# Layer normalisations of batches two to eight as ScalarE activations with scale and bias

**Profile.** How to read it: one execution, slowest core, us unless ns; L and a number is a source line. 1 busy time by engine, 2 the same in 40 slices (tenths; PEclk the granted TensorE clock), 3 DMA queues, 4 the chain that set the end, 5 groups by cost and what they waited for, 6 DMA issues and landing times. The chain is left out here.

```text
span 1218.5 us, 19967 instructions
## 1 busy us (share of the span) xinstructions
PE 1120.3 (92%) x7000; PEld 986.9 (81%) x7000; DVE 846.8 (69%) x1955; ACT 679.7 (56%) x1436; POOL 819.4 (67%) x894
## 2 busy tenths in 40 slices
PE   3899999999999999999999989038999999999997
PEld 2788889888888888888888874027999999999996
DVE  4688897897887987987988855864555554554433
ACT  3566666666666566666666654005455554654542
POOL 3897898897897887987987841034474664754535
PEclk9899999999999999999999999558999999999999
DMA  5000100100100200101100003311442433524223
GB/s 194 1 19 1 44 27 1 44 27 2 44 27 1 71 1 9 62 1 35 36 1 36 18 1 109 109 39 42 113 124 33 124 75 70 135 36 105 28 25 35
DMA packets 42212, 58.10 MB, mean 48 GB/s; under 512 B 8897, under 2 KB 34945, under 8 KB 41985
## 3 DMA queue, kind: packets, MB, share of 16 engines
q0 software_dynamic: 13824, 21.24, 9.9%
q1 hardware_dynamic: 28288, 35.58, 8.7%
HBM read 35.71 MB, written 16.91 MB: 43 GB/s over the span
## 5 line engine op out<-in xcount | busy, mean ns | idle before, releaser
L270 ACT ACTIVATE prob<-prob,row_min 128x512 f32<-128x512 f32 (+3 forms) x256 | 142.0, 557 | 130.2 <-DVE row_min L406 130.2
L1145 DVE TENSOR_TENSOR hT_lo<-hid,hT_hi 128x512 fp32r<-128x512 f32 x124 | 86.5, 697 | 171.5 <-ACT hT_hi L1301 158.6
L1298 ACT ACTIVATE hid<-up,b_e 128x512 f32<-128x512 f32 x128 | 88.0, 687 | 157.4 <-PE up L1407 145.0
L883 POOL DMA_INDIRECT x<-routed_rows,tokens x64 | 84.9, 1326 | 107.5 <-DVE tokens L1139 89.7
L198 POOL TENSOR_SCALAR prob<-prob,row_inv 128x512 f32<-128x512 f32 (+3 forms) x256 | 134.5, 538 | 12.1 <-DVE row_inv L413 9.3
L206 POOL TENSOR_TENSOR q_sin<-q_sin,rope_t 128x512 f32<-128x512 f32 x64 | 82.2, 1285 | 77.9 <-ACT q_sin L294 77.9
L348 DVE TENSOR_TENSOR pT_lo<-bank,pT_hi 128x384 fp32r<-128x384 f32 (+1 forms) x192 | 108.6, 591 | 16.2 <-ACT pT_hi L252 15.9
L894 POOL TENSOR_SCALAR y<-y,gate 128x256 f32<-128x256 f32 x60 | 32.2, 548 | 128.0 <-issue 127.4
L406 DVE CUSTOM_DVE_ANT_0 prob<-bank,mask_row 128x512 f32<-128x512 f32 (+3 forms) x256 | 114.8, 486 | 2.2 <-PE bank L544 0.2
L903 POOL DMA_INDIRECT out<-y,tokens x60 | 97.1, 1619 | 16.2 <-issue 13.9
L598 PE MATMUL bank<-ident,prob 128*128 128x128 f32 x640 | 101.4, 272 | 0.5 <-DVE pT_lo L348 0.5
(11 more groups left out here) (257 smaller groups left out, 3888.3 us busy)
## 6 DMA issues: line engine op xcount, KB each, us to landing
raw<-in_w SPq DMA_DIRECT2D x16, 1024.0 KB
emb_res<-emb SPq DMA_DIRECT2D x8, 512.0 KB, 3.7
out<-h SPq DMA_DIRECT2D x8, 512.0 KB, 2.9
routed_rows<-x SPq DMA_DIRECT2D x8, 512.0 KB, 3.0
x<-in_wq SPq DMA_DIRECT2D x1, 1024.0 KB, 5.0
x<-in_wk SPq DMA_DIRECT2D x1, 1024.0 KB, 5.2
x<-in_wv SPq DMA_DIRECT2D x1, 1024.0 KB, 7.3
x<-in_wo SPq DMA_DIRECT2D x1, 1024.0 KB, 10.0
```

What stands on the lines that cost most here:

```text
L270: nc.scalar.activation(pr, pr, ACT.Exp, bias=row_min[:, h % 2, k:k + 1], scale=-1.0, accum_out=row_sum[:, h % 2, k:k + 1]).then_inc(s["exp ...
L1145: nc.vector.tensor_tensor(out, in_, hi.bitcast(F32), ALU.subtract)\
L1298: nc.scalar.activation(hid[:, t % 2, :], up_ps[t % 2][:], ACT.Gelu, bias=bias)
```

**Old kernel.**

- time, median of 3 runs: 1213.01 us (1212.61 to 1213.76)
- profiled execution: its own time, and its span: 1220.49 us, 1218.5 us
- TensorE clock granted, mean: 0.968 of full
- busy share of the span: PE, DVE, ACT, POOL: 92%, 69%, 56%, 67%
- 175 to 265 us (attention): PE, DVE, ACT, POOL busy of 90.00 us: 88.89, 77.07, 58.65, 77.11 us
- 90 to 700 us: VectorE's `x2` normalisations, 28 of 128x256: 32.3 us, mean 1192 ns
- 90 to 700 us: VectorE's `xn` normalisations, 28 of 128x256: 25.1 us, mean 935 ns

**Task.**

```python
def _layernorm(x, axis=-1, eps=1e-05):
    m = jnp.mean(x, axis=axis, keepdims=True)
    v = jnp.var(x, axis=axis, keepdims=True)
    return (x - m) / jnp.sqrt(v + eps)

h = take(weight, token_ids)                       # 8 x 512 x 256
h = h + attention(_layernorm(h), w_aq, w_ak, w_av, w_ao)   # rope, causal softmax
h = h + experts(_layernorm(h), Wr, W1, b1, W2, b2)
```

**Patch.** VectorE computes, for each batch, `shift = -mean * rstd` as one operation on 128x4 in slot 6 (`shift2` in slot 4). ScalarE then computes `xn = Identity(rstd * emb + shift)` block by block, behind the swap of slot 7, and `x2` likewise from `h2` behind the swap of slot 5. The eight VectorE operations per batch go. The first batch's `xn` stays on VectorE, and the last batch's `x2` is made elsewhere, as before.

```diff
+            # ScalarE
+            def scaled(out, in_, rstd_of, shift_of, tb):
+                return nc.scalar.activation(out, in_, ACT.Identity, bias=shift_of[:, tb:tb + 1],
+                                            scale=rstd_of[:, tb:tb + 1])
+
+            def normalise(b):
+                after(act, "shift_done", b)
+                after(act, "h2_out", 16 * (b - 1))
+                after(act, "xt_tr", KT * b)
+                for tb in range(TB):
+                    last = scaled(xn[:, tb, :], emb[:, tb, :], rstd, shift, tb)
+                last.then_inc(s["xn_ready"], 1)
+
+            def normalise2(b):
+                after(act, "shift2_done", b + 1)
+                if isinstance(b, int) and b == 0:
+                    act.wait_ge(s["w_lo"], 4)
+                for tb in range(TB):
+                    scaled(x2[:, b * TB + tb, :], h2[:, tb, :], rstd2, shift2, tb)\
+                        .then_inc(s["x2_ready"], 1)
                     if live:
                         swap(b, h)
+                    if h == 5 and not (isinstance(b, int) and b == 0):
+                        normalise2(b - 1)
+                    if len(slots) == H and h == 7:
+                        normalise(b + 1)
                     if ok(h - 1):
                         exp(b, h - 1, 0)
             # VectorE
-            def normalise(b, blocks):
-                after(dve, "rstd_done", b + 1)
-                after(dve, "h2_out", 16 * (b - 1))
-                after(dve, "xt_tr", KT * b)
-                for tb in blocks:
-                    last = nc.vector.tensor_scalar(xn[:, tb, :], emb[:, tb, :], mean_var[:, tb, 0:1],
-                                                   rstd[:, tb:tb + 1], ALU.subtract, ALU.mult)
-                if TB - 1 in blocks:
-                    last.then_inc(s["xn_ready"], 1)
+            def shift_of(b):
+                after(dve, "rstd_done", b + 1)
+                after(dve, "xn_ready", b)
+                nc.vector.scalar_tensor_tensor(shift[:], mean_var[:, :, 0], -1.0, rstd[:],
+                                               ALU.mult, ALU.mult).then_inc(s["shift_done"], 1)
-            def normalise2(b, blocks):
+            def shift2_of(b):
                 after(dve, "rstd2_done", b + 1)
-                for tb in blocks:
-                    nc.vector.tensor_scalar(
-                        x2[:, bass.ds(b * TB + tb, 1), :].rearrange("p o m -> p (o m)"),
-                        h2[:, tb, :], mean_var2[:, tb, 0:1], rstd2[:, tb:tb + 1],
-                        ALU.subtract, ALU.mult).then_inc(s["x2_ready"], 1)
+                after(dve, "x2_ready", TB * b)
+                nc.vector.scalar_tensor_tensor(shift2[:], mean_var2[:, :, 0], -1.0, rstd2[:],
+                                               ALU.mult, ALU.mult).then_inc(s["shift2_done"], 1)
...
-                if h == 4:
-                    normalise2(b - 1, range(2 * half, 2 * half + 2))
...
-                if more and h == 6:
-                    normalise(b + 1, blocks)
...
                         minimum(b, h - 1, 1)
                         minimum(b, h - 1, 2)
+                    if h == 4 and not (isinstance(b, int) and b == 0):
+                        shift2_of(b - 1)
+                    if len(slots) == H and h == 6:
+                        shift_of(b + 1)
                     side_work(b, h, len(slots) == H, 0)
```

More of the change, by code:

```diff
@@ L66, in build_attention @@
         rstd2 = sb("rstd2", [P, TB])
+        shift, shift2 = sb("shift", [P, TB]), sb("shift2", [P, TB])
         xT = [sb(f"xT_{p}", [P, KT, T], F32R) for p in ("hi", "lo")]
@@ L90, in build_attention @@
             out_done r_evac
-            stats2_done aggr2_done var2_eps rstd2_done apart""".split()
+            shift_done shift2_done stats2_done aggr2_done var2_eps rstd2_done apart""".split()
         s = {n: sem(n) for n in names} | shared
@@ L361, in aggregate, with first_normalise @@
                 last.then_inc(s["aggr_done"], 1)
-            def normalise(b, blocks):
-                after(dve, "rstd_done", b + 1)
-                after(dve, "h2_out", 16 * (b - 1))
-                after(dve, "xt_tr", KT * b)
-                for tb in blocks:
+            def first_normalise():
+                after(dve, "rstd_done", 1)
+                for tb in range(TB):
                     last = nc.vector.tensor_scalar(xn[:, tb, :], emb[:, tb, :], mean_var[:, tb, 0:1],
                                                    rstd[:, tb:tb + 1], ALU.subtract, ALU.mult)
-                if TB - 1 in blocks:
-                    last.then_inc(s["xn_ready"], 1)
+                last.then_inc(s["xn_ready"], 1)
+            def shift_of(b):
[3 more added lines that the diff above has]
+                                               ALU.mult, ALU.mult).then_inc(s["shift_done"], 1)
             def xt(b):
@@ L439, in aggregate2 @@
                 last.then_inc(s["aggr2_done"], 1)
-            def normalise2(b, blocks):
+            def shift2_of(b):
                 after(dve, "rstd2_done", b + 1)
-                if isinstance(b, int) and b == 0:
-                    dve.wait_ge(s["w_lo"], 4)
-                for tb in blocks:
-                    nc.vector.tensor_scalar(
-                        x2[:, bass.ds(b * TB + tb, 1), :].rearrange("p o m -> p (o m)"),
-                        h2[:, tb, :], mean_var2[:, tb, 0:1], rstd2[:, tb:tb + 1],
-                        ALU.subtract, ALU.mult).then_inc(s["x2_ready"], 1)
+                after(dve, "x2_ready", TB * b)
+                nc.vector.scalar_tensor_tensor(shift2[:], mean_var2[:, :, 0], -1.0, rstd2[:],
+                                               ALU.mult, ALU.mult).then_inc(s["shift2_done"], 1)
             def layernorm2(b, h, half):
@@ L474, in _ @@
             aggregate(0)
-            normalise(0, range(TB))
+            first_normalise()
             after(dve, "w_hi", 1)
```

**Forecast.** The prediction took TensorE to bound the eight attention batches. From 1213.0 us it subtracted 6.8 us of waits for oT_lo and added 0.3 us, giving 1206.5 us, with a range of 1204.8 to 1210.5 us.

**Outcome.** Run time stayed within half a per cent, down by 0.23%.

The changed kernel takes 1210.11 us (median of 20 runs, 1208.38 to 1211.62) against 1212.45 us for the kernel before (20 runs beside them, 1210.90 to 1214.58): a ratio of 0.9977, 95% interval 0.9972 to 0.9983. It is faster by 2.3 us, where 6.5 were forecast.

The account below looks back on a forecast made before the run.

Parts of the forecast that it names:

- the counted wait: TensorE's seven waits on VectorE's oT_lo between 90 and 700 us, one a batch, 6.8 us together, expected to go.
- TensorE's only waits are the seven for oT_lo, and VectorE's normalisation is their cause: Attention, 90 to 700 us: waits of 6.8 us together, because half the second normalisation, 2.50 us, runs ahead of oT_lo.
- That should remove the whole wait, 7 x 1.0 = about 7 us: With the eight blocks a batch off VectorE, oT_lo follows ScalarE directly and TensorE's wait goes: about 7 us gained.
- the term of 6.8 us: TensorE's seven waits for oT_lo in attention, subtracted in full from the kernel's 1213.0 us.
- VectorE's relief in the first normalisation is on no wait and worth nothing by itself: Taking the first normalisation, 2.30 us a pair, off VectorE touches no wait of TensorE, so it gains nothing by itself.
- Four activations take at most 2.0 us, in a gap of 1.6 in head 8; the gap in x2's head is wider: ScalarE behind the swap: at 0.50 us each, overrun up to 0.4 us in head 8, 2.8 us over seven, little expected.
- the sum had 0.3 us: The loss added to the forecast time, 1213.0 - 6.8 + 0.3, with little delay expected from ScalarE's added activations.
- xn is in time for the transposes: Eighth head: four activations from 271.7 end at 273.7 us at worst, before TensorE's transposes at 274.05.
- The swap of head 8 comes earlier: Eighth head: VectorE's normalisation, 2.30 us from 266.43, had pushed q_cos back; this delay goes, widening ScalarE's gap.
- 0.84 for faster by over 0.2%: Whole kernel: chance 0.84 of faster by over 0.2%, against 0.10 for within 0.2% and 0.06 for slower.
- a delay through ScalarE: Activations overrunning ScalarE's gap push oT_hi, oT_lo and TensorE back, up to 0.4 us each, 7 x 0.4 = 2.8 us.

**Why the prediction was wrong.**

The main cause of the small gain: in batches two to seven GpSimd, not VectorE, set the pace of heads 5 to 8, before and after, and the change took only 0.26 us per batch off GpSimd's work. Two runs show it from both sides. With the x2 normalisation alone moved to ScalarE, which takes the counted wait away from TensorE and leaves GpSimd's stretch as it was (40.76 us for 40.77), the kernel took 1213.06 us against 1213.08. With one GpSimd operation of 1.05 us (the power that makes rstd2) left out of the kernel before, and both normalisations left on VectorE, it took 1205.66 us against 1213.63.

From its q_sin in head 4 (its first operation of that head) to the end of its kT_lo just behind the start of head 8, GpSimd stands idle only before its own gathers, 0.15 to 0.31 us each; one of these gaps is put down to VectorE's mean_var, with the same 0.31 us as another that is put down to nobody. The GpSimd timeline of the kernel before, one batch (in brackets: idle before, and what ended it):

```profile
227.81 1.29 POOL L206 TENSOR_TENSOR q_sin<-q_sin,rope_t 128x512 f32<-128x512 f32 x1 [2.39 <-ACT q_sin L294]
...
239.28 1.05 POOL L190 TENSOR_TENSOR rstd<-rstd,neg_half 128x4 f32<-128x4 f32 x1
240.32 1.28 POOL L206 TENSOR_TENSOR q_sin<-q_sin,rope_t 128x512 f32<-128x512 f32 x1
241.68 1.28 POOL L212 TENSOR_TENSOR q_cos<-q_cos,q_sin 128x512 f32<-128x512 f32 x1
...
264.13 0.65 POOL L198 TENSOR_SCALAR prob<-prob,row_inv 128x256 f32<-128x256 f32 x1
...
267.24 1.34 POOL L218 TENSOR_TENSOR kT_lo<-k_cos,kT_hi 128x512 fp32r<-128x512 f32 x1
269.02 1.60 POOL L198 TENSOR_SCALAR prob<-prob,row_inv 128x512 f32<-128x512 f32 x3 [0.44 <-DVE row_inv L413]
```

And of the changed kernel:

```profile
226.04 1.29 POOL L207 TENSOR_TENSOR q_sin<-q_sin,rope_t 128x512 f32<-128x512 f32 x1 [2.39 <-ACT q_sin L295]
...
238.53 1.27 POOL L207 TENSOR_TENSOR q_sin<-q_sin,rope_t 128x512 f32<-128x512 f32 x1
...
262.30 0.49 POOL L199 TENSOR_SCALAR prob<-prob,row_inv 128x256 f32<-128x256 f32 x1
...
265.25 1.30 POOL L219 TENSOR_TENSOR kT_lo<-k_cos,kT_hi 128x512 fp32r<-128x512 f32 x1
...
269.27 1.30 POOL L207 TENSOR_TENSOR q_sin<-q_sin,rope_t 128x512 f32<-128x512 f32 x1 [1.13 <-ACT q_sin L295]
```

The stretch is 267.24 + 1.34 - 227.81 = 40.77 us before and 265.25 + 1.30 - 226.04 = 40.51 after. It shrank by 0.26 us, and so did the batch period, 86.97 to 86.71. Over all kernels, medians of six batches:

| kernel | GpSimd stretch | heads 5 to 8 on TensorE | batch period | ratio to before |
|---|---|---|---|---|
| before | 40.77 | 43.45 | 86.97 | 1 |
| the change | 40.51 | 43.13 | 86.71 | 0.9977 |
| the change, x2's activations split over two heads | 40.53 | 43.13 | 86.71 | 0.9973 |
| only xn on ScalarE | 40.61 | 43.22 | 86.80 | 0.9992 |
| only x2 on ScalarE | 40.76 | 43.48 | 87.07 | 1.0002 |
| before, GpSimd's power operation (1.05 us) left out | 39.67 | 42.39 | 85.89 | 0.9935 |
| the change, power left out | 39.27 | 41.92 | 85.52 | 0.9909 |
| split, power left out | 39.32 | 41.93 | 85.52 | 0.9925 |

Period less stretch is 46.2 to 46.3 us in all eight. By itself this does not say who leads, since both ends of the stretch lie close to fixed places of TensorE's heads; the two runs named above do. In the last two kernels every head is at TensorE's own length (10.55 us, 10.24 for the eighth), so there TensorE is the limit again; above them the length of GpSimd's work decides.

The eighth batch shows the other case. There GpSimd has no gathers to make, and in the kernel before it stood idle for 0.77 us waiting for VectorE (which also has less to do there, so this batch alone would prove little). TensorE's wait for oT_lo was 0.41 us, the change took head 5 from 11.21 to 10.55 us, nothing came back in head 6, and leaving out the power operation instead changed nothing (11.20 us). So where GpSimd had room, VectorE's normalisation held head 5, and its removal paid in full.

Point by point:

- *TensorE's only waits are the seven for oT_lo, and VectorE's normalisation is their cause.* The rows were read rightly (six waits of about 1.06 us and one of 0.41), the cause only half. VectorE's pair took 2.50 us there, but one such operation takes 0.40 us at its shortest in the same trace, against a mean of 1.19. The pair's second member started at 241.7, near the end of GpSimd's q_sin (240.32 + 1.28 = 241.60), and oT_lo at 243.03, just behind the end of q_cos (241.68 + 1.28 = 242.96). With the power operation left out of the kernel before, GpSimd's instructions fell otherwise, the pair took 1.68 us, and the wait shrank to 0.24 us with no change on VectorE. The Trainium skill, "SBUF — State Buffer", section "Who interferes with whom", says that VectorE in a two-port mode and GpSimd hold a port pair they share for a whole instruction, and that whichever issues first blocks the other. By that rule a VectorE operation that came second ends with GpSimd's, and the trace fits it: the pair ended at 240.61 + 2.50 = 243.11, 0.15 us behind q_cos. In which mode it ran, no row shows.
- *That should remove the whole wait, 7 x 1.0 = about 7 us.* This is the step that failed: the term of 6.8 us was counted as time of the kernel. The wait did go, but nothing was asked about what stood behind it. Head 5 fell from 11.86 to 10.93 us, still 0.4 above an undisturbed head (10.55), as the transposes now stood behind GpSimd's scaling of the 512 wide rows. Head 6 grew from 10.53 to 11.18 us. In its place the runs show 0.26 us a batch, as much as GpSimd's stretch shrank, and 0.66 us in head 5 of the eighth. With x2 alone moved, which removes the same wait, the kernel measured 1.0002 of the time before.
- *VectorE's relief in the first normalisation is on no wait and worth nothing by itself.* It was worth a little. xn alone on ScalarE gave 0.9992, an interval that still reaches 1.0002, but in its trace the stretch of GpSimd fell by 0.16 us and the period by 0.17. Some of it can be seen: GpSimd's scaling of 128x256 took 0.65 us beside VectorE's normalisation and 0.49 us without. And TensorE did stand in head 7, in a gap that the view of waits does not list. In the kernel before, the output products there start 0.34 us after the products ahead of them, where the step is 0.13 us in an undisturbed head, again behind a normalisation and oT_lo:

```profile
263.15 1.35 DVE L368 TENSOR_SCALAR h<-emb,mean_var,rstd 128x256 f32<-128x256 f32 x2
264.43 0.68 DVE L348 TENSOR_TENSOR oT_lo<-bank,oT_hi 128x512 fp32r<-128x512 f32 x1
...
264.82 0.28 PE L544 MATMUL bank<-kT_hi,qT_lo 128*128 128x256 f32 x1
265.16 0.39 PE L544 MATMUL bank<-wo_hi,oT_hi 128*128 128x256 f32 x1
```

  Head 7 took 10.85 us before and 10.55 with xn alone moved.
- *Four activations take at most 2.0 us, in a gap of 1.6 in head 8; the gap in x2's head is wider.* They took 2.08 us. The wider gap, 2.33 us, lies in head 5, where VectorE had made x2; the activations stand in head 6, where the gap was 1.59 us. ScalarE in heads 5 and 6 of the kernel before:

```profile
240.04 0.72 ACT L270 ACTIVATE prob<-prob,row_min 128x512 f32<-128x512 f32 x1 [2.33 <-DVE row_min L406]
...
252.05 0.72 ACT L270 ACTIVATE prob<-prob,row_min 128x512 f32<-128x512 f32 x1 [1.59 <-DVE row_min L406]
```

  So head 6 was mis-sized: it grew by 0.65 us, and the sum had 0.3 us for all heads of all batches. But this loss is no cost of the activations themselves. Split over two heads they fit their gaps, and the four heads still took 43.13 us; with the power operation left out, all four together cost nothing, and the swap came at 2.9 us of the head and not at 3.7. The Trainium skill, "ScalarE: Activation LUTs", section "Rules for kernel authors", budgets about 0.3 us for an activation with its bias from memory and 0.83 ns for an element, by which an estimate for four of 256 is 2.05 us; the 2.08 us of the trace agree.
- *xn is in time for the transposes.* Right: 271.29 against 271.78 us. *The swap of head 8 comes earlier.* Right, by 0.2 us within the head, and head 8 still grew by 0.17.
- *0.84 for faster by over 0.2%.* The forecast had the direction. The gain is 0.23% (0.17 to 0.28), hardly clear of the 0.2%, and a third of the 6.5 us forecast. That 1210.11 us still lies inside the range 1204.8 to 1210.5 is luck: the upper end was set with a delay through ScalarE in view, and what held the time was GpSimd, which the forecast did not weigh.

What stays open: leaving out the power operation moves GpSimd's instructions against VectorE's as well as shortening its work, and the two effects were not parted. In the split kernel, where no VectorE normalisation stands in these batches, leaving it out still took 1.19 us off the period, which speaks for the length of the work, but does not prove it. And the undisturbed heads took 10.55 us in every kernel with activations for the normalisation and 10.53 in the two without; over eight heads this is about 0.15 us a batch, so by estimate 1 us of the 4.2 us that the gain fell short, and no row shows its cause.

**What to carry to other kernels.**

A wait row names the engine that came last, and removing it can gain no more than the distance to the next engine behind; so before a wait is counted as gain, follow every engine that runs without a gap through the same stretch. An engine that is 86% busy on average can be the pacemaker for half of a batch: add up its work from its last wait to its next one and hold it against the period. And where one step becomes shorter and the next one longer by nearly as much, test the sum over several steps, not the step.

**What the runs showed of the hardware.**

Small VectorE operations with two inputs in SBUF are not cheap beside a busy GpSimd: the two new 128x4 operations took 0.9 us each in the mean (seven took 6.3 us, six 5.4), one of them 0.39 us, so the change gave back 1.8 us of VectorE a batch. The one in head 5 ended at 238.87 + 0.96 = 239.83, with GpSimd's q_sin (238.53 + 1.27 = 239.80). The short one, in the eighth batch, met a short GpSimd operation, the scaling of 128x256, and ended with it too: 672.45 + 0.39 = 672.84 against 672.35 + 0.48 = 672.83. GpSimd's power on 128x4 took 1.05 us, nearly as long as its additions on 128x512 (1.29 us).
